# Ten multiplications of the identity with itself ahead of each wait for eight gathered slots

### Which function is being tuned?

```python
h = x @ W
norm = dinv[src] * dinv[dst]
msg = h[src] * norm[:, None]
out = jax.ops.segment_sum(msg, dst, num_segments=n) + b
return jax.nn.relu(out)
```

### What was edited?

In the loop that sums the slots of a convolution, TensorE waits for the first PSUM buffer of the next group to be free, multiplies the f32 identity matrix (128x128) with itself ten times into that buffer, and only then waits for the group's gathers and one-hot matrices. The first product of the group begins its sum anew, so nothing of what the ten wrote remains. A convolution has 52 groups, so the two of them get 1040 more multiplications.

```diff
+FILL = 10
...
                 with pe.Fori(0, TURNS) as i:
                     for q in range(NG):
+                        pe.wait_ge(sem(f"{st}_acc"), BODY + i * BODY + q * GRP + 1 - GRP)
+                        for k in range(FILL):
+                            pe.matmul(PB[0][:, 0:P], IDENT[:, :], IDENT[:, :], start=True, stop=True)
                         pe.wait_ge(sem(f"{st}_in{q}"), 16 * GRP * (i + 1))
                         pe.wait_ge(sem(f"{st}_oh"), i * NG + q + 1)
                         for k in range(GRP):
```

### Where does the old version spend its time?

The page is one execution under the profiler, slowest core; times in us unless marked ns, Lnnn a source line. Parts: engine busy times, 40 slices in busy tenths (PEclk is TensorE's granted clock), DMA queues, the critical chain, the costliest instruction groups (busy, mean ns, idle before and its releaser), DMA issues. The chain is left out here.

```text
span 3529.4 us, 36462 instructions
## 1 busy us (share of the span) xinstructions
PE 2153.9 (61%) x9539; PEld 1447.8 (41%) x9540; DVE 1775.9 (50%) x4121; ACT 420.6 (12%) x935; POOL 1428.2 (40%) x1346
## 2 busy tenths in 40 slices
PE   4109953343444787444444339999857676776597
PEld 3007741121122335311111127777646555655376
DVE  7467863343344764533344353333546555656434
ACT  1003220000001210200000012222210010111122
POOL 1810007676674110376767620000066666664100
PEclk9559986676576887766667669999967676677799
DMA  3201025454443000444444420000033233332000
GB/s 110 63 20 29 0 78 144 138 141 136 137 137 95 0 0 6 153 136 136 140 132 137 138 67 1 0 0 0 31 94 86 79 82 81 83 88 54 27 15 22
DMA packets 119912, 266.02 MB, mean 75 GB/s; under 512 B 34432, under 2 KB 63659, under 8 KB 119724
## 3 DMA queue, kind: packets, MB, share of 16 engines
q0 software_dynamic: 75872, 227.17, 23.1%
q1 hardware_dynamic: 43980, 38.16, 3.6%
HBM read 245.19 MB, written 19.80 MB: 75 GB/s over the span
## 5 line engine op out<-in xcount | busy, mean ns | idle before, releaser
L372 POOL DMA_INDIRECT BIG<-parts,SRCI x832 | 846.6, 1018 | 847.9 <-DMA parts<-BIG 496.5
L504 PE MATMUL PB<-BIG,OH 128*128 128x256 bf16 x2496 | 508.7, 349 | 726.7 <-issue 347.1
L372 POOL DMA_INDIRECT BIG<-table,SRCI x416 | 428.8, 1031 | 741.0 <-DMA table<-ACC 500.7
L1203 DVE TENSOR_TENSOR ACC<-ACC,PB 128x256 f32 x832 | 349.8, 420 | 735.3 <-remote 394.8
L504 PEld LDWEIGHTS PB<-BIG,OH 128*128 128x128 bf16 x2496 | 227.7, 116 | 1008.0 <-issue 566.9
L710 PE MATMUL PB<-BIG,WA 128*128 128x264 f32 x832 | 309.2, 524 | 177.0 <-issue 75.1
L710 PEld LDWEIGHTS PB<-BIG,WA 128*128 128x128 f32 x832 | 195.8, 253 | 246.0 <-DVE ACC L1505 109.3
L1505 DVE TENSOR_TENSOR ACC<-ACC,PB 128x264 f32 x416 | 177.1, 426 | 214.6 <-remote 152.9
L1404 DVE SCALAR_TENSOR_TENSOR X<-PB,SMALL,X 128x256 f32 (+1 forms) x200 | 96.8, 484 | 218.9 <-PE PB L643 218.9
L634 PE MATMUL PB<-XT,WA 128*128 128x320 f32 x640 | 186.1, 447 | 7.5 <-DVE X L1411 7.5
L643 PE MATMUL PB<-WB,BIG 128*128 128x256 f32 x800 | 186.2, 389 | 0.0
(11 more groups left out here) (325 smaller groups left out, 2499.4 us busy)
## 6 DMA issues: line engine op xcount, KB each, us to landing
BIG<-parts,SRCI POOLq DMA_INDIRECT x832
parts<-BIG SPq DMA_DIRECT2D x10, 960.0 KB, 4.1
BIG<-table,SRCI POOLq DMA_INDIRECT x416
table<-ACC SPq DMA_DIRECT2D x10, 660.0 KB, 3.4
X<-in_x SPq DMA_DIRECT2D x1, 3072.0 KB
out<-X SPq DMA_DIRECT2D x4, 640.0 KB
WA<-in_L_ffn_w SPq DMA_DIRECT2D x1, 2048.0 KB
WB<-in_L_ffn_w SPq DMA_DIRECT2D x1, 2048.0 KB
```

The lines of the kernel that those rows point to most:

```text
L372: g.indirect_dma_start(out=ring[:, k * width:(k + 1) * width], out_offset=None, in_=rows, in_offset=bass.IndirectOffsetOnAxis(ap=SRCI[:, n ...
L504: mm = pe.matmul(PB[k][:, 0:width], OHB[:, ((q % 2) * GRP + k) * P:((q % 2) * GRP + k + 1) * P], GT[:, (q * GRP + k) * W3 + part * D:(q * ...
L1203: v.tensor_tensor(dst, dst, PB[k][:, 0:width], ALU.add).then_inc(sem(f"{st}_acc"), 1)
```

### What were the times without the change?

| what | value |
|---|---|
| time, median of 3 runs | 3513.99 us (3510.52 to 3516.07) |
| time of the profiled execution | 3531.09 us |
| its span | 3529.4 us |
| mean granted TensorE clock | 0.756 of full speed |
| TensorE matmul busy | 2153.9 us (61%), 9539 instructions |
| VectorE busy | 1775.9 us (50%) |
| GpSimd busy | 1428.2 us (40%) |
| the gathers of both convolutions, GpSimd | first start 519.9 us, last start 2062.1 us, 832 instructions |

### Faster or slower?

The kernel now needs 0.70% more time.

| | kernel before | changed kernel |
|---|---|---|
| median of 22 runs each | 3515.65 us (3488.53 to 3528.39) | 3537.65 us (3520.58 to 3552.23) |
| ratio | | 1.0070, 95% interval 1.0051 to 1.0089 |
| profiled execution, its span | 3529.4 us | 3520.1 us |
| mean granted TensorE clock | 0.756 | 0.792 |

A forecast was written before the change was run, and what follows sets the result against it. The prediction took GpSimd's gathers to bound the convolutions, with the ten multiplications hidden in TensorE's waiting. About nothing on the path plus 2 us for unfinished multiplications gave 3516 us, range 3494 to 3556 us.

The forecast's parts named there:

- The gathers set the pace: In both convolutions: GpSimd's gathers at 1.25 us a slot bound the time, 10.8 us a group, about 562 us a convolution.
- GpSimd waited for TensorE's products only 39.4 us, 16 times: In both convolutions together, before the change: GpSimd's whole waiting for TensorE's products, read from the profile.
- 2 us in its sum: In the convolutions: allowance of 2 us for groups that find the ten multiplications unfinished when their gathers are in.
- The time of the ten multiplications: On TensorE: 2.7 to 4.8 us a group, 284 to 497 us in all, fitting into time waiting for gathers.
- A higher clock shortens nothing: On TensorE: a higher granted clock gains nothing while gathers or VectorE's additions set the pace.
- The slower side: At low clock the ten cost 4.8 us, backlog groups 9.6 us, GpSimd's wait doubles: about 3553 us; slower chance 0.37.
- the range: For the whole changed kernel: 3494 to 3556 us around the predicted 3516 us.
- The likeliest case, within 0.2%: For the whole kernel: time changes by no more than 0.2% either way; chance 0.42.

### Why was the prediction right and where it was wrong?

**The main cause of the measured outcome.** The changed kernel is slower by 0.7% because of the number of TensorE instructions that the change adds, not because of the time that they take. With three multiplications of 512, 512 and 256 columns in place of the ten (12 recorded instructions a group instead of 40, and 347.6 instead of 335.6 us of busy time) the kernel took 1.0018 of the time before, interval 0.9995 to 1.0040. With twenty short ones (40 recorded instructions, 92.9 us) it took 1.0080, interval 1.0058 to 1.0102. With sixty short ones (120, 240.3 us) it took 1.0419. The number explains what added instructions cost; it is no general rule, for with a third of the products' instructions the kernel before became slower (1.0049, 1.0024 to 1.0073). The way from instructions to time leads over the ring of gathered slots: while GpSimd gathers, TensorE's signals and instructions come in steps of about 0.70 us, VectorE's additions fall behind, the ring fills, and GpSimd pauses. In both convolutions together GpSimd waited 109.9 us in 38 waits before and 151.4 us in 69 waits after, and the two stretches grew by 31.5 us in the profiled executions; the medians of the whole kernel differ by 22 us. This way is read from one profiled execution of each kernel and is not tested by itself.

**The gathers set the pace: right, but not all of it was counted.** The forecast took 562 us for a convolution by the gathers alone. It took 612.7 and 617.0 us before, and most of the rest is GpSimd's waiting at the full ring.

**"GpSimd waited for TensorE's products only 39.4 us, 16 times": this is the step that failed.** It took the one idle entry with TensorE's name. The entry "remote" (ended by an update whose author the profile does not know) of the same view is the same wait, since GpSimd waits for nothing else inside these loops; with it the wait was 109.9 us. The forecast therefore saw a ring that is nearly always ready, and put about nothing on the path, 2 us in its sum against the 22 us measured. In fact GpSimd paused for over 0.9 us 14 times in each convolution, and whatever lets TensorE's signals fall behind earlier brings the next pause earlier.

**The time of the ten multiplications: right, and beside the point.** The forecast gave 2.7 to 4.8 us a group; 335.6 us of busy time over 104 groups is 3.2 us. They do fit into the idle time of TensorE. With the products cut to a quarter of their columns (274.4 instead of 508.7 us of busy time) the kernel before took 0.9985 (0.9964 to 1.0007), so their time does not set the pace, and with twenty short multiplications that took 92.9 instead of 335.6 us the cost stayed, so that of the added work does not either.

**A higher clock shortens nothing: right.** The granted clock of the convolutions rose from 0.65 to 0.73 and 0.74, and they became longer. By itself that could hide a gain. But with the products cut to a quarter of their columns the clock fell to 0.50, its lower level of 1.2 GHz, and the time stayed (0.9985); and with twenty short multiplications it was 0.61 to 0.62, and they cost as much as the ten. The Trainium skill's page "TensorE: Matmul & The Clock Gate", in its section "Part 1: The HAM clock gate", has TensorE at 1.2 GHz when idle and at 2.4 GHz when busy; the trace agrees in that the granted share rose together with TensorE's busy time, from 254.0 of 614.0 us to 387.0 of 627.5 us in the first convolution.

**The slower side.** The forecast had a slower way through a low clock, a backlog worked off at 9.6 instead of 5.8 us a group, and a doubled wait of 39.4 us. The waits did grow, by 41.5 us, and GpSimd's pause is where the time went. But the cause named was the ten's duration at a low clock, and twenty short multiplications that take about a quarter of that time cost as much. The measured time lies inside the range, and the waits grew by about the 39.4 us of that path. That is luck, for the path that was priced is not the one that was taken. The likeliest case, within 0.2%, did not come.

**What stays open.** Why TensorE's signals are late while GpSimd gathers. With rows of 512 instead of 1536 bytes, and the ten multiplications kept, the kernel took 1.0077, with a third of the bytes and half of the packets (13312 instead of 26624 in the first convolution), so it is neither of the two. The fetching of the added code is not it either, as far as the profile records it: the two instruction queues moved 5 packets in the first convolution before, 5 with the ten and 7 with sixty short multiplications, few beside the 277 steps of over 0.5 us that matmuls of one slot lay apart with the ten. Whether it is GpSimd's issuing, or the records that the profile itself takes of each instruction, was not separated; if it is the records, the cost would be in part one of recording. The Trainium skill's page "Perfetto Trace Analysis", in its section on a Tensor Engine instruction, says that a matmul's recorded end is an estimate and that the semaphore is updated once PSUM has confirmed the writes; the trace agrees in that an update came 13.6 us after the recorded end, and cannot tell a late product from a late signal. The Trainium skill's page "NOTIFIC — the notification-queue block", in section 7.1, says that the block that writes such records can hold an engine back when it fills; no run here shows it. Open is also why the kernel before with one product a slot instead of three took 1.0049 (1.0024 to 1.0073): fewer instructions did not help there. It is not the clock, which was 0.50 there and also 0.50 with all products kept at a quarter of their columns, which cost nothing.

### What carries over to other kernels?

When an engine's added work is meant to hide in its idle time, price it by its instructions as well as by its duration: 40 short or long instructions a group cost 0.7 to 0.8% here, 12 that took as long cost 0.2% (interval -0.05% to 0.40%), 120 cost 4.2%. This is shown for work added beside a stream of gathers; taking two thirds of the products away did not save time. Read the wait of a ring's producer from every entry that can only be that wait, "remote" included, before calling a stretch free of waits. A higher granted clock did not help here: at 0.73 and 0.74 the convolutions were longer, at 0.50 with narrow products the kernel was as fast.

### What was not expected of the hardware?

While gathers ran, a semaphore update of TensorE was recorded 13.6 us after its product's recorded end, and updates, additions and matmuls came at multiples of about 0.70 us: additions 7.70 us apart in a stretch with three products a slot, 4.20 us in one with one product, sixty short added matmuls, where they were held up, 0.72 us apart. When GpSimd paused at the full ring, eight updates came within 0.35 us (1085.29 to 1085.64 us). A gather of 128 rows of 512 bytes took GpSimd as long as one of 1536 bytes (0.944 and 0.946 us in the median).
